# Expert rows rounded up to 128: 31 tiles of 256 rows and 8 tiles of 128

### What is the reference?

```
logits = einsum('bsd,de->bse', layernorm(h), router_w) + router_b
probs = softmax(logits); topv, topi = top_k(probs, 2)
gates = sum(one_hot(topi) * topv[..., None], axis=-2)
for e in range(8):
    y = gelu(x @ w1[e] + b1[e]) @ w2[e] + b2[e]
    out = out + gates[..., e:e + 1] * y
return h + out
```

### What does the change do?

The table now holds 31 tiles of 256 rows (NWIDE) and then 8 of 128 (NNARROW). Each expert gets as many whole pairs of 128 rows as the 31 wide tiles still hold when its turn comes, and the rest of its 128-row pieces go to narrow tiles. After each region's last row 128 rows of padding are laid in place of 256. In the stage of the experts all operations of a narrow tile work on one block of 128 rows, and the loops over tiles are divided in a wide and a narrow loop, with some steps between written out.

```diff
 ROWS = 256
 RP = ROWS // 128
 REGION = 4256
-NTILE = (NTOK * TOPK + E * (ROWS - 1)) // ROWS
+NHALF = (NTOK * TOPK + E * 127) // 128
+NNARROW = E
+NWIDE = (NHALF - NNARROW) // 2
+NTILE = NWIDE + NNARROW
 PW = 272
 NTAB = NTILE + 2
 SPARE = E * REGION
...
@@ -396,9 +399,12 @@
         step_i, tile_i, exp_i = (carve(1, [n], I32) for n in (STEPS, NTAB, E))
         step, tile, expert = carve(1, [1, STEPS]), carve(1, [NTAB, 1]), carve(1, [1, E])
         over, mine, work = carve(1, [E, STEPS]), carve(1, [NTAB, E]), carve(1, [NTAB, E])
-        used, need, begin, base = (carve(1, [E]) for _ in range(4))
-        ends = [carve(1, [E]) for _ in range(2)]
-        row_f, any_f, exp_f = (carve(1, [NTAB]) for _ in range(3))
+        over2, step_half, expert_col = carve(1, [E, STEPS]), carve(1, [1, STEPS]), carve(1, [E, 1])
+        upto, square = carve(1, [E, E]), carve(1, [E, E])
+        used, need, pairs, given = (carve(1, [E]) for _ in range(4))
+        bounds, base = carve(1, [4, E]), carve(1, [2, E])
+        hi, lo = (bounds[:, :, :].rearrange("p (k t) e -> p t k e", t=2)[:, t, :, :] for t in range(2))
+        row_f, any_f, exp_f, at_row = (carve(1, [NTAB]) for _ in range(4))
         part_i, part = carve(128, [RP], I32), carve(128, [RP])
         padding = carve(128, [RP, PW])
         os_ = sb("os", [128, NG + 1, S], F32)
@@ -577,8 +583,7 @@
 
             for e in experts_:
                 at = queue.value_load(starts[0:1, e:e + 1], min_val=0, max_val=SPARE)
-                queue.dma_start(rows[bass.ds(at, ROWS), :].rearrange("(p t) w -> p t w", p=128),
-                                padding).then_inc(padded, 16)
+                queue.dma_start(rows[bass.ds(at, 128), :], padding[:, 0, :]).then_inc(padded, 16)
 
         with nc.Block() as block:
             @block.sync
@@ -1105,6 +1110,13 @@
                 dve.tensor_copy(expert[:, 0, :], exp_i[:, :])
                 dve.drain()
                 dve.tensor_scalar(padding[:, :, D + E], part[:, :], float(NTOK), None, ALU.add).then_inc(pad_laid, 1)
+                dve.tensor_scalar(step_half[:, 0, :], step[:, 0, :], 128.0, None, ALU.add)
+                dve.tensor_copy(expert_col[:, :, 0], exp_i[:, :])
+                dve.tensor_scalar(at_row[:, 0:NWIDE], tile[:, 0:NWIDE, 0], float(ROWS), None, ALU.mult)
+                dve.tensor_scalar(at_row[:, NWIDE:NTAB], tile[:, NWIDE:NTAB, 0], 128.0, None, ALU.mult)
+                dve.drain()
+                dve.tensor_tensor(upto[:, :, :], expert_col[:, :, :].broadcast_to([1, E, E]),
+                                  expert[:, :, :].broadcast_to([1, E, E]), ALU.is_ge)
                 logits(LAST, BSC + 1)
                 choose(LAST)
                 gates(LAST, LAST % 2)
@@ -1117,40 +1129,59 @@
                     dve.tensor_tensor(o, a, b, op)
                     dve.drain()
 
+                def sums(o, a):
+                    tt(square[:, :, :], upto[:, :, :], a.unsqueeze(1).broadcast_to([1, E, E]), ALU.mult)
+                    dve.tensor_reduce(o, square[:, :, :], AX.X, ALU.add)
+                    dve.drain()
+
                 tt(used[:, :], count[0:1, :], region0[0:1, :], ALU.subtract)
-                tt(over[:, :, :], used[:, :].unsqueeze(2).broadcast_to([1, E, STEPS]),
-                   step[:, :, :].broadcast_to([1, E, STEPS]), ALU.is_gt)
-                dve.tensor_reduce(need[:, :], over[:, :, :], AX.X, ALU.add)
+                stepped = [1, E, STEPS]
+                tt(over[:, :, :], used[:, :].unsqueeze(2).broadcast_to(stepped),
+                   step_half[:, :, :].broadcast_to(stepped), ALU.is_gt)
+                dve.tensor_reduce(pairs[:, :], over[:, :, :], AX.X, ALU.add)
+                tt(over2[:, :, :], used[:, :].unsqueeze(2).broadcast_to(stepped),
+                   step[:, :, :].broadcast_to(stepped), ALU.is_gt)
+                dve.tensor_reduce(need[:, :], over2[:, :, :], AX.X, ALU.add)
+                sums(hi[:, 0, :], pairs[:, :])
+                tt(lo[:, 0, :], hi[:, 0, :], pairs[:, :], ALU.subtract)
+                dve.tensor_scalar(bounds[:, 0:2, :], bounds[:, 0:2, :], float(NWIDE), None, ALU.min)
                 dve.drain()
-                src = need
-                for k, shift in enumerate((1, 2, 4)):
-                    dst = ends[k % 2]
-                    dve.tensor_copy(dst[:, 0:shift], src[:, 0:shift])
-                    tt(dst[:, shift:E], src[:, shift:E], src[:, 0:E - shift], ALU.add)
-                    src = dst
-                last = src
-                tt(begin[:, :], last[:, :], need[:, :], ALU.subtract)
-                dve.scalar_tensor_tensor(out=base[:, :], in0=begin[:, :], scalar=-float(ROWS), in1=region0[0:1, :],
+                tt(given[:, :], hi[:, 0, :], lo[:, 0, :], ALU.subtract)
+                tt(need[:, :], need[:, :], pairs[:, :], ALU.add)
+                dve.scalar_tensor_tensor(out=need[:, :], in0=given[:, :], scalar=-2.0, in1=need[:, :],
                                          op0=ALU.mult, op1=ALU.add)
                 dve.drain()
-                wide = [1, NTAB, E]
-                tt(mine[:, :, :], tile[:, :, :].broadcast_to(wide),
-                   begin[:, :].unsqueeze(1).broadcast_to(wide), ALU.is_ge)
-                tt(work[:, :, :], tile[:, :, :].broadcast_to(wide),
-                   last[:, :].unsqueeze(1).broadcast_to(wide), ALU.is_lt)
+                sums(hi[:, 1, :], need[:, :])
+                dve.tensor_scalar(hi[:, 1, :], hi[:, 1, :], float(NWIDE), None, ALU.add)
+                dve.drain()
+                tt(lo[:, 1, :], hi[:, 1, :], need[:, :], ALU.subtract)
+                dve.scalar_tensor_tensor(out=base[:, 0, :], in0=lo[:, 0, :], scalar=-float(ROWS),
+                                         in1=region0[0:1, :], op0=ALU.mult, op1=ALU.add)
+                dve.scalar_tensor_tensor(out=base[:, 1, :], in0=given[:, :], scalar=float(ROWS),
+                                         in1=region0[0:1, :], op0=ALU.mult, op1=ALU.add)
+                dve.drain()
+                dve.scalar_tensor_tensor(out=base[:, 1, :], in0=lo[:, 1, :], scalar=-128.0, in1=base[:, 1, :],
+                                         op0=ALU.mult, op1=ALU.add)
+                parts = ((0, 0, NWIDE), (1, NWIDE, NTAB))
+                for k, a, z in parts:
+                    size = [1, z - a, E]
+                    dve.tensor_tensor(mine[:, a:z, :], tile[:, a:z, :].broadcast_to(size),
+                                      lo[:, k:k + 1, :].broadcast_to(size), ALU.is_ge)
+                    dve.tensor_tensor(work[:, a:z, :], tile[:, a:z, :].broadcast_to(size),
+                                      hi[:, k:k + 1, :].broadcast_to(size), ALU.is_lt)
+                dve.drain()
                 tt(mine[:, :, :], mine[:, :, :], work[:, :, :], ALU.mult)
-                tt(work[:, :, :], mine[:, :, :], expert[:, :, :].broadcast_to(wide), ALU.mult)
+                tt(work[:, :, :], mine[:, :, :], expert[:, :, :].broadcast_to([1, NTAB, E]), ALU.mult)
                 dve.tensor_reduce(exp_f[:, :], work[:, :, :], AX.X, ALU.add)
                 dve.tensor_reduce(any_f[:, :], mine[:, :, :], AX.X, ALU.add)
                 dve.drain()
-                tt(work[:, :, :], mine[:, :, :], base[:, :].unsqueeze(1).broadcast_to(wide), ALU.mult)
+                for k, a, z in parts:
+                    size = [1, z - a, E]
+                    dve.tensor_tensor(work[:, a:z, :], mine[:, a:z, :], base[:, k:k + 1, :].broadcast_to(size), ALU.mult)
+                dve.drain()
                 dve.tensor_reduce(row_f[:, :], work[:, :, :], AX.X, ALU.add)
-                dve.drain()
-
-                dve.scalar_tensor_tensor(out=tile[:, :, 0], in0=tile[:, :, 0], scalar=float(ROWS), in1=any_f[:, :],
-                                         op0=ALU.mult, op1=ALU.mult)
-                dve.drain()
-                tt(row_f[:, :], row_f[:, :], tile[:, :, 0], ALU.add)
+                tt(at_row[:, :], at_row[:, :], any_f[:, :], ALU.mult)
+                tt(row_f[:, :], row_f[:, :], at_row[:, :], ALU.add)
                 dve.scalar_tensor_tensor(out=row_f[:, :], in0=any_f[:, :], scalar=-float(SPARE), in1=row_f[:, :],
                                          op0=ALU.mult, op1=ALU.add)
                 dve.drain()
...
@@ -1466,7 +1497,26 @@
         BT, BH, BY = (0, 7), 1, 5
         JB = 512 // ROWS
         HC = FC // 2
-        LOOPED = (NTILE - 2) // 2
+        WIDE_LOOP = (1, (NWIDE - 1) // 2 - 1)
+        WIDE_END = 2 * WIDE_LOOP[1]
+        PAIR = NWIDE // 2
+        NARROW_LOOP = (PAIR + 1, (NTILE - 2) // 2)
+        NARROW_END = 2 * NARROW_LOOP[1]
+        LAST = NTILE - 1
+
+        def halves(i):
+            return RP if i < NWIDE else 1
...
+        def turned(u, n):
+            return ps[:, BT[u], 0:DC * ROWS].rearrange("p (c n) -> p c n", c=DC)[:, :, 0:n * 128]
+
...
-                def load(i, u):
+                def load(i, u, n):
                     r = sp.value_load(table[0:1, 0, bass.ds(i, 1)], min_val=0, max_val=SPARE)
```

(234 more changed lines are left out.)

### Where does the old version spend its time?

One profiled execution on the slowest core, in us unless ns is written; L12 is line 12 of the kernel. 1 busy time (PEld: TensorE's weight loads), 2 busy tenths in 40 slices (PEclk: granted clock), 3 DMA queues, 4 the chain that ended last, 5 costly groups with the idle time before them and its releaser, 6 DMA issues. The chain is left out here.

```text
span 1045.9 us, 28694 instructions
## 1 busy us (share of the span) xinstructions
PE 963.1 (92%) x9287; PEld 810.4 (77%) x9288; DVE 670.8 (64%) x1802; ACT 539.2 (52%) x1058; POOL 255.8 (24%) x299
## 2 busy tenths in 40 slices
PE   1999789999999999999988879999999999999996
PEld 1888667777777777777766869988989889898895
DVE  4223677888888888888894635555655556555563
ACT  1223587878887888887875032423324233232331
POOL 3000000122222222212123502323323233232333
PEclk9899699999999999999996889999999999999999
DMA  4122012223322223222222522321323213232220
GB/s 86 54 67 67 30 52 65 66 84 92 87 76 84 79 90 90 84 82 76 74 76 83 163 89 43 57 36 32 61 41 57 46 34 56 41 57 44 41 43 1
DMA packets 71332, 67.69 MB, mean 65 GB/s; under 512 B 20924, under 2 KB 62838, under 8 KB 71158
## 3 DMA queue, kind: packets, MB, share of 16 engines
q1 hardware_dynamic: 51286, 48.97, 16.9%
q0 software_dynamic: 19424, 16.99, 9.3%
q10 hardware_dynamic: 576, 1.11, 0.3%
HBM read 38.98 MB, written 29.89 MB: 66 GB/s over the span
## 5 line engine op out<-in xcount | busy, mean ns | idle before, releaser
L1515 ACT ACTIVATE hg<-ps,b1s 128x256 f32<-128x256 f32 x312 | 122.4, 475 | 275.9 <-PE ps L1660 275.9
L1660 PE MATMUL ps<-xs,ws 128*128 128x256 bf16 x1872 | 210.6, 273 | 0.3 <-issue 0.3
L1675 PE MATMUL ps<-ws,hs 128*128 x1872 | 210.6, 273 | 0.0
L1660 PEld LDWEIGHTS ps<-xs,ws 128*128 x1872 | 183.1, 98 | 21.7 <-issue 0.5
L1675 PEld LDWEIGHTS ps<-ws,hs 128*128 128x128 bf16 x1872 | 183.2, 98 | 20.8
L1620 POOL DMA_INDIRECT out<-yt,target x78 | 126.5, 1621 | 51.1 <-issue 51.1
L816 POOL TENSOR_TENSOR rstd<-var_e,minus_half 125x2 f32<-125x2 f32 x33 | 25.7, 778 | 441.6 <-DVE var_e L926 441.6
L666 ACT ACTIVATE p<-ps 125x752 f32<-125x752 f32 x128 | 102.1, 798 | 18.9 <-PE ps L1189 17.3
L1559 DVE CAST hs<-hg 128x1024 bf16<-128x1024 f32 x78 | 54.2, 694 | 83.9 <-ACT hg L1515 83.9
L1561 DVE TENSOR_TENSOR hs<-hg,hs 128x1024 bf16<-128x1024 f32 x78 | 95.6, 1226 | 2.7
L682 ACT ACTIVATE qs<-ps 2x500 fp32r<-2x500 f32 x128 | 74.2, 579 | 32.4 <-PE ps L1221 30.6
(11 more groups left out here) (207 smaller groups left out, 1624.5 us busy)
## 6 DMA issues: line engine op xcount, KB each, us to landing
wraw<-in_L_ffn_w SPq DMA_DIRECT2D x128, 128.0 KB
tile_in<-rows SPq DMA_DIRECT2D x39, 272.0 KB, 3.0
h_ln<-acc SPq DMA_DIRECT2D x17, 250.0 KB
acc<-ws SPq DMA_DIRECT2D x16, 250.0 KB
h_new<-acc SPq DMA_DIRECT2D x16, 250.0 KB
out<-h_new SPq DMA_DIRECT2D x16, 250.0 KB
rows<-p SPq DMA_DIRECT2D x5, 272.0 KB
out<-yt,target POOLq DMA_INDIRECT x78
```

The costliest lines, as they stand in the source:

```text
L1515: ins = act.activation(hg[u][:, j, :], hidden(j), ACT.Gelu, bias=b1s[:, bass.ds(e, 1), j])
L1660: mm = pe.matmul(hidden(j), w, xs[u][:, c, xp, :], start=n == 0, stop=n == 3 * DC - 1)
L1675: mm = pe.matmul(ps[:, BY + u, t * D:(t + 1) * D], hs[u][:, j, hp, t * 128:(t + 1) * 128], w, start=j == 0 and hp == 0 and wp == 0, stop=j ...
```

### How fast was the old version?

| | |
|---|---|
| time, median of three | 1046.97 us |
| the profiled execution's own time | 1047.64 us |
| its span | 1045.9 us |
| TensorE matmul, busy | 963.1 us (92%) |
| VectorE, busy | 670.8 us (64%) |
| ScalarE, busy | 539.2 us (52%) |
| GpSimd, busy | 255.8 us (24%) |
| tile table, first to last operation | 593.16 to 601.56 us |
| first instructions of the expert block | 605.95 us |
| first up matmul; last result of VectorE | 612.43 us; 1039.02 us |

### Faster or slower?

The kernel now needs 2.8% less time.

| | before | after |
|---|---|---|
| time, median of four | 1047.28 us | 1017.57 us (1016.59 to 1019.50) |
| ratio | | 0.9721, 95% interval 0.9701 to 0.9741 |
| the profiled execution's own time; its span | 1047.64; 1045.9 us | 1016.59; 1014.7 us |
| first operation of the tile table; its last | 593.16; 601.56 us | 591.50; 601.49 us |
| first up matmul | 612.43 us | 610.18 us |

The change is faster by 29.7 us, where 42 were forecast. The spans differ by 31.2 us. Of these, 2.3 come before the first up matmul, nothing in the wide tiles (332.8 us against 332.5 from the first up to that of tile 31), 27.4 from there to the last matmul (92.3 us against 64.9) and 1.4 behind it.

What follows compares the result with a forecast made beforehand. The prediction took TensorE to bound the expert stage. From 1047 us it subtracted 41 for eight narrow tiles and 3 for the tail, and added 2 for the tile table: 1005 us, range 1000 to 1013.

Steps and rivals of the forecast that it cites:

- TensorE bounds the expert stage: Expert stage: TensorE is busy 389.00 of 389.00 us, and a wide tile costs 10.92 us.
- A narrow tile's matmuls take 5.6 us: Narrow tiles, expert stage: up 2.75, transposes 0.22 and down 2.62 us, saving 5.3 us against a wide tile.
- What else could set the narrow period?: Narrow tiles: ScalarE and VectorE's 2.9 us nearly tie with TensorE's 2.84 of transposes and down; 0.2 us a tile allowed.
- The warming matmuls: 200 matmuls of 128x128, 12.14 us at clock 0.93, used to price narrow up matmuls at about 57 ns each.
- The gelu and split chain nearly ties: Narrow tiles, end of up to low half of x: estimated 2.9 us against TensorE's 2.84 of transposes and down.
- The scatters fit in the tile's time: Narrow tiles: scatters got no term of their own; they were named only among what might keep a tile about 10.9 us.
- Eight narrow tiles save 5.1 us each: Expert stage: 8 of 39 tiles become narrow and save 41 us together, after the 0.2 us a tile allowed.
- The array's term: Narrow tiles: TensorE's matmul work falls from 10.92 to 5.6 us a tile.
- The tail loses 3 us: End of kernel: the second of two scatters goes, 1.86 us, and about 1 us of the last result.
- The table adds 2 us: Tile table: about 13 more serial VectorE operations lengthen its chain about 2.6 us, partly hidden by scatters; 2 us added.
- The strongest contrary case: Narrow tiles keep about 10.9 us, bound by weight loads, gelu, split, scatter or queue: 1049 us; slower 0.015, within 0.2% 0.015.

### Why was the forecast right in direction and wrong in size?

The forecast was 1005 us, with a range of 1000 to 1013; the kernel took 1017.57. The main cause of the miss: TensorE's sequencer, which works through the engine's stream of instructions and the register operations in it, and not its array, sets the time of a narrow tile, 8.05 us where 5.8 were forecast.

- **TensorE bounds the expert stage, and the wide tiles stay as they are.** Right. A wide tile takes 10.92 us in both kernels, and the 31 of them 332.8 and 332.5 us.
- **A narrow tile's matmuls take 5.6 us: 2.75 for up at 128 columns, 0.22 for transposes, 2.62 for down.** Right as to the array. With the weights of the narrow tiles at a fixed address, up takes 2.69 us from its first start to that of the transposes, 56 ns a matmul, and a tile 5.76. The Trainium skill, "TensorE: Matmul & The Clock Gate", section "Wait — 56ns, not 53.3ns?", states 55.6 ns for a warm matmul of 128 columns, and the trace agrees.
- **What else could set the narrow period? Only the gelu and split chain and the scatters were looked at, and 0.2 us a tile allowed.** This is the step that failed. The address of each weight tile is worked out from the expert's register: 32 register operations in up and 16 in down, 124 ns from one to the next, and 0.84 us for each load of the expert. That stream takes 8.05 us a tile on average. Halving the columns halves the array's work, but none of these: in the kernel before, too, the 32 operations of an up of 256 columns take 4.0 us (944.6 to 948.6), hidden behind 5.24 us of matmuls, so the term could have been read there. With fixed addresses in the narrow tiles the kernel took 1001.84 us, with fixed addresses in up alone 1003.94, against 1017.57. The warming matmuls that gave 61 ns each (in a stretch at granted clock 0.93, 588.3 to 600.5 us) had a fixed address, and no address was worked out between them, so they priced the array only. The Trainium skill, "Perfetto Trace Analysis", section "Sequencer Loop", says that an engine instruction is pushed to the engine's queue and a control instruction executed by the sequencer. The trace agrees: the first two narrow ups stand behind a wide down, in which the sequencer had got ahead (its first register operation came at 941.5 us, the first matmul at 942.7), and took 3.2 us; in the later ones it was 0.1 us ahead, and they took 4.2 to 4.4.
- **The gelu and split chain nearly ties, at 2.9 us.** Right. With fixed addresses it runs from 968.68 to 971.64 us, 2.96 us, and holds the next up's weight loads in two of the tiles, by 0.3 us at most. It is not what holds the changed kernel.
- **The scatters fit in the tile's time.** Right. Without those of the narrow tiles a tile still takes 8.05 us, although the chain of waits puts 15% of the span on them. That chain goes back from the last scatter through earlier ones, and does not ask whether they held TensorE.
- **Eight narrow tiles save 5.1 us each, 41 us.** Measured 27.4, from 92.3 to 64.9 us between the up of tile 31 and the last matmul. With fixed addresses that stretch was 50.8 us, a saving of 41.5. So the sequencer took back the missing 14 us. The array's term was right, and the kernel that it describes is the one with fixed addresses, 1001.84 us.
- **The tail loses 3 us.** It lost 1.4. The second scatter went, worth 1.86 us as forecast. But from the last matmul to the last result the time fell by 0.4 us and not by 1 (1.54 to 1.12), and the copy of the row numbers, which waits in both kernels for the scatter before to land, came 1.70 us after the last result (1008.75 to 1010.45) where it had come 0.67 after.
- **The table adds 2 us.** It added none. It grew from 8.40 to 9.99 us, by 1.6 where 2.6 were estimated, and the expert block started 12.04 us after its first operation, where it had started after 12.79. With 2 us of idle operations put into the table of the kernel before, the start came no later either (12.05 us after the first operation, one run). The start fits the landing of the scatters that run beside the table, 5.1 to 5.9 us behind the last one's issue in six traces; that they alone set it is not shown.
- **What the forecast had no term for.** The table's first operation came 1.7 us earlier in the trace after. Traces of the changed kernel and its variants have it anywhere from 589.1 to 593.8 us, so that is scatter between runs and no gain of the change.

The sum, by spans: 27.4 + 1.4 + 2.3 = 31.1 of 31.2 us.

The strongest contrary case, that a narrow tile keeps 10.9 us because something other than the array binds, had the right kind of mechanism and too large a price; of what it named (weight loads, gelu, split, scatter, queue) none was priced on the side of TensorE's own stream of instructions.

### What carries over to other kernels?

When a matmul is made smaller, count what stands between the matmuls in the engine's own stream: register operations for computed addresses, loads of registers and branches do not shrink with the data. Look in the trace of the kernel before for the sequencer's rows, multiply their number by their spacing (here 48 x 124 ns, 6.0 us), add the loads of registers (here one or two a tile, 0.8 to 1.0 us each), and compare that with the new time of the array, not the old. Take the price of a small matmul from a row whose addresses are computed in the same way, and do not take a chain that runs through DMAs for the cause until the DMAs have been taken away.

### What did the runs show of the hardware?

- A register operation of TensorE's sequencer is recorded at 46 ns, but successive ones start 124 ns apart with one or two matmuls between. Three matmuls of 128 columns with two such operations take 248 ns in place of 168 (3 x 56). The same spacing stands between matmuls of 256 columns, where it is hidden. What fills the 124 ns beyond the 46 is not shown.
